# A four-layer graph network: edge ranges from samples and turned by TensorE, and normalization steps on ScalarE

**Profiler page.** One profiled execution on the slowest core, in us unless ns is written; L12 is line 12 of the kernel. 1 busy time (PEld: TensorE's weight loads), 2 busy tenths in 40 slices (PEclk: granted clock), 3 DMA queues, 4 the chain that ended last, 5 costly groups with the idle time before them and its releaser, 6 DMA issues. The chain is left out here.

```text
span 1829.9 us, 43572 instructions
## 1 busy us (share of the span) xinstructions
PE 1443.3 (79%) x12367; PEld 1312.5 (72%) x12367; DVE 1358.2 (74%) x2872; ACT 944.8 (52%) x1850; POOL 542.4 (30%) x576
## 2 busy tenths in 40 slices
PE   0079976999999983699999999869999799997000
PEld 0045556999999983698888888859999799996000
DVE  3199935999999978588888888846666577777165
ACT  0012245888888863477776777553444444444000
POOL 0300020000000011488788888740000000002384
PEclk9999998999999997799999999988999899999555
DMA  4100002333332200222222222100000000002222
GB/s 114 15 0 0 0 7 102 107 107 109 107 107 107 108 24 0 106 91 93 90 91 94 92 88 93 39 1 1 0 0 0 1 0 0 0 0 47 42 66 63
DMA packets 63472, 96.65 MB, mean 53 GB/s; under 512 B 25879, under 2 KB 37678, under 8 KB 63428
## 3 DMA queue, kind: packets, MB, share of 16 engines
q1 hardware_dynamic: 55028, 92.31, 14.7%
q0 software_dynamic: 4800, 3.59, 0.9%
q10 hardware_dynamic: 3600, 0.23, 0.1%
HBM read 89.25 MB, written 6.82 MB: 52 GB/s over the span
## 5 line engine op out<-in xcount | busy, mean ns | idle before, releaser
L1085 PE MATMUL sums<-hs,kept 125*125 125x260 f32 x2500 | 387.3, 296 | 0.8 <-ACT kept L1111 0.8
L1599 POOL TENSOR_TENSOR second<-message,first 128x520 fp32r<-128x520 f32 x250 | 343.2, 1388 | 130.0 <-ACT first L1762 128.5
L1085 PEld LDWEIGHTS sums<-hs,kept 125*125 125x125 f32 x2500 | 323.2, 189 | 1.1 <-issue 1.1
L1111 ACT CAST kept<-dense 125x500 fp32r<-125x500 f32 (+1 forms) x350 | 186.0, 532 | 233.1 <-PE dense L1074 233.1
L1034 DVE TENSOR_TENSOR arena<-ids,node_pairs 128x1000 bf16<-128x1000 bf16 (+1 forms) x300 | 215.4, 761 | 93.1 <-PE dense L1074 88.3
L1382 PE MATMUL edge_rows<-hs,from_target 125*128 125x256 f32 x1250 | 280.3, 307 | 0.0
L1336 ACT ACTIVATE first<-edge_rows,scale 128x256 fp32r<-128x256 f32 x525 | 237.2, 478 | 28.1 <-PE edge_rows L1382 25.5
L1668 DVE TENSOR_TENSOR message<-edge_rows,scale 128x520 f32<-128x520 f32 (+1 forms) x325 | 215.5, 672 | 44.6 <-PE edge_rows L1864 41.0
L1289 DVE SCALAR_TENSOR_TENSOR second<-edge_rows,scale,first 128x256 fp32r<-128x256 f32 x525 | 234.9, 477 | 16.7 <-ACT first L1336 14.0
L1864 PE MATMUL edge_rows<-hs,from_target 125*128 125x260 f32 x1250 | 229.5, 305 | 1.2
L1762 ACT CAST first<-message 128x520 fp32r<-128x520 f32 x250 | 156.4, 627 | 116.6 <-DVE message L1668 114.2
(11 more groups left out here) (188 smaller groups left out, 2573.2 us busy)
## 6 DMA issues: line engine op xcount, KB each, us to landing
arena<-rows_dram SPq DMA_DIRECT2D x100, 406.2 KB
arena<-rows_dram SPq DMA_DIRECT2D x100, 375.0 KB
targets_dram<-hx SPq DMA_DIRECT2D x25, 127.0 KB
x_sb<-in_x SPq DMA_DIRECT2D x1, 3125.0 KB
out_dram<-x_sb SPq DMA_DIRECT2D x5, 625.0 KB
w_sb<-in_w SPq DMA_DIRECT2D x4, 256.0 KB
dst_w<-in_dst ACTq DMA_DIRECT2D x25, 9.0 KB, 1.7
src_w<-in_src SPq DMA_DIRECT2D x25, 9.0 KB, 1.7
```

The source lines that it names most:

```text
L1085: last = pe.matmul(sums[slot][:, 0:FX], kept[(slot + g) % 2][:, b, :], m["hs"][:, part, i + b, :], start=i + b == 0 and part == 0, stop=i ...
L1111: act.copy(kept[(slot + g) % 2][:, 0:n, :], dense[(slot + g) % 2][:, 0:n * P].rearrange("p (b n) -> p b n", n=P)).then_inc(block_kept, 1)
L1599: pool.tensor_tensor(second[:, p, 0:wide], message[:, p, 0:wide], first[:, p, 0:wide].bitcast(F32), ALU.subtract).then_inc(seconds, 1)
```

**Timings so far.**

| | before |
|---|---|
| median of three runs | 1831.39 us (1830.02 to 1834.67) |
| the profiled execution | 1831.61 us, span 1829.9 us |
| first window load issued / first sort step | 47.3 us / 93.95 us |
| TensorE, VectorE, ScalarE, GpSimd busy over the span | 79%, 74%, 52%, 30% |
| the same from 400 to 500 us (weighted layer) | 98%, 95%, 86%, 7% |
| the same from 900 to 1000 us (attention layer) | 96%, 88%, 71%, 81% |

**Reference program.**

```python
edge_index = jnp.stack([src, dst])
x = _layernorm(x + _L0_gnn_ref(x, src, dst, edge_weight, kernel, bias))      # sum of w * (x@W)[dst] by src, relu
x = _layernorm(x + _L1_gnn_ref(x, edge_index, W, a_l, a_r))                  # graph attention, 4 heads
x = _layernorm(x + _L2_gnn_ref(x, edge_index, node_vec, W, b))               # hypergraph: by dst, then by src
x = _layernorm(x + _L3_gnn_ref(x, edge_index, weight, attn_l, attn_r))       # softmax over heads, one edge a node

def _L0_gnn_ref(x, edge_row, edge_col, edge_vals, kernel, bias):
    h = x @ kernel
    msgs = edge_vals[:, None] * h[edge_col]
    agg = jax.ops.segment_sum(msgs, edge_row, num_segments=N)
    return jax.nn.relu(agg + bias)
...
def _layernorm(x, axis=-1, eps=1e-05):
    m = jnp.mean(x, axis=axis, keepdims=True)
    v = jnp.var(x, axis=axis, keepdims=True)
    return (x - m) / jnp.sqrt(v + eps)
```

**Patch.** The first part samples dst: of the sorted list only every 25th edge is compared with the bounds, all 25 bounds in one operation, and a window starts at the sampled edge at or before the tile's first. The loads of x, the weights and the small tensors move behind the window loads. A window is loaded as 18 rows of 128 edges, seven tiles to a group of partitions, on three queues, in two parts (14 and 11 tiles); VectorE casts it and TensorE turns it so that edges lie along the partitions. The arithmetic of the second part runs after the second sorted tile. The second part of the change moves work to ScalarE: in the weighted layer four buckets a tile are taken whole by ScalarE instead of two by ScalarE and two by VectorE, and in the weighted and the attention layer ScalarE writes the normalized rows as new * inv + (-mean * inv).

```diff
-            for j in range(TILES):
-                vec.wait_ge(made, 6 + j)
-                vec.tensor_scalar(less, dst_f, float(P * j), None, ALU.is_lt, ALU.add,
-                                  accum_out=below[:, j:j + 1]).then_inc(made, 1)
+            vec.tensor_copy(dst_f, dst_i[:, :].rearrange("p (k s) -> p k s", s=STEP)[:, :, 0]).then_inc(made, 1)
+            vec.tensor_tensor(less, dst_f.rearrange("p (o k) -> p o k", o=1).to_broadcast([P, TILES, SAMPLES]),
+                              bounds.rearrange("p (j o) -> p j o", o=1).to_broadcast([P, TILES, SAMPLES]),
+                              ALU.is_lt).then_inc(made, 1)
+            vec.tensor_reduce(below, less, AX.X, ALU.add).then_inc(made, 1)
...
-            sync.dma_start(m["x"][:, :, :], d["x"].rearrange("(t p) f -> p t f", p=P)).then_inc(loaded, 16)
...
-            sync.wait_ge(loaded, 16 * 12)
...
-        def load_windows(eng, tile, name, landed):
-            with eng.Fori(0, TILES) as j:
-                start = eng.value_load(m["starts"][0:1, at(j)], min_val=0, max_val=E - WIN)
-                eng.dma_start(tile[:, at(j), :],
-                              d[name][bass.ds(start, WIN)].rearrange("(p o c) -> p o c", p=128, o=1)
-                              ).then_inc(landed, 16)
+PARTS = ((0, 14), (14, TILES))
+TO_LOAD = {"sync": ((0, 5), (14, 18)), "scalar": ((5, 10), (18, 22)), "gpsimd": ((10, 14), (22, TILES))}
+        def load_windows(eng, name):
+            for k, (start, stop) in enumerate(TO_LOAD[name]):
+                for j in range(start, stop):
+                    group, r = divmod(j, 7)
+                    at_edge = eng.value_load(m["starts"][0:1, j:j + 1], min_val=0, max_val=E - WIN)
+                    for key in ("src", "dst", "ew"):
+                        eng.dma_start(windows[key][CH * r:CH * r + CH, group, :],
+                                      d[key][bass.ds(at_edge, WIN)].rearrange("(c p) -> c p", p=128)
+                                      ).then_inc((pool_in if name == "gpsimd" else win_in)[k], 16)
...
+            to_float(0)
+            prepare(0)
...
-            in_pairs(vec, sort_tile)
+            sort_tile(0, 0, True)
+            to_float(1)
+            sort_tile(1, 1, True)
+            prepare(1)
+            with vec.Fori(0, TILES // 2 - 1) as pair:
+                sort_tile(2 * pair + 2, 0, True)
+                sort_tile(2 * pair + 3, 1, True)
+            sort_tile(TILES - 1, 0, False)
...
+            def spread(k):
+                for key in ("ew", "src", "dst"):
+                    for group in ((0, 1), (2, 3))[k]:
+                        rows_of = min(7 * CH, CH * (TILES - 7 * group))
+                        first = CH * 7 * (group - 2 * k)
+                        last = pe.transpose(edges[k][key][:, first:first + rows_of],
+                                            as_float[key][0:rows_of, group, :], m["ident"][0:rows_of, 0:rows_of])
+                last.then_inc(spread_out, 1)
...
+    def scale(self, act, j):
+
+        act.wait_ge(self.rooted, j + 1)
+        act.activation(self.shift[:, :], self.less_mean[:, :], ACT.Copy, scale=self.inv[:, :]
+                       ).then_inc(self.shifted, 1)
+        act.wait_ge(self.shifted, j + 1)
+        act.activation(self.m["x"][:, at(j), :].rearrange("p o f -> p (o f)"), self.new, ACT.Identity,
+                       bias=self.shift[:, :], scale=self.inv[:, :]).then_inc(self.step, 1)
...
-WHOLE0 = ((6, 18), (12, 23))
+WHOLE0 = ((4, 11, 17, 23), ())
...
-        fin_at = dict(zip([6, 8, 9, 11, 14], range(fin.parts - 1))) | {18: fin.parts - 1}
+        fin_at = dict(zip([6, 8, 9, 11, 14], range(fin.parts - 1)))
...
+                    if last is not None and i == 18:
+                        fin.scale(act, last)
...
-        fin_at = {0: {4: (0,), 5: (1,), 8: (2, 3, 4), 11: (5,)},
-                  1: {4: (0, 1), 5: (2, 3), 8: (4, 5, 6), 11: (7,)}}[kind]
+        fin_at = {0: {4: (0,), 5: (1,), 8: (2, 3, 4)}, 1: {4: (0, 1), 5: (2, 3), 8: (4, 5, 6)}}[kind]
...
+                    if last is not None and u == 10:
+                        fin.scale(act, last)
```

More of the change, by code:

```diff
@@ L43 @@
 ARENA = 5000
+STEP = 25
+SAMPLES = GEN // STEP
+PARTS = ((0, 14), (14, TILES))
+TO_LOAD = {"sync": ((0, 5), (14, 18)), "scalar": ((5, 10), (18, 22)), "gpsimd": ((10, 14), (22, TILES))}
 MAGIC = 12582912.0
@@ L108, in load_and_starts @@
         dst_i = ctx.enter_context(nc.sbuf_tensor("dst_i", [P, GEN], I32))
-        dst_f = m["arena"][0:P, 0:GEN]
-        less = m["arena"][0:P, GEN:2 * GEN]
-        below = m["arena"][0:P, 2 * GEN:2 * GEN + TILES]
+        dst_f = m["arena"][0:P, 0:SAMPLES]
+        bounds = m["arena"][0:P, 32:32 + TILES]
+        less = m["arena"][0:P, 64:64 + TILES * SAMPLES].rearrange("p (j k) -> p j k", k=SAMPLES)
+        below = m["arena"][0:P, 600:600 + TILES]
         grid = ctx.enter_context(nc.sbuf_tensor("grid", [128, 128], I32))
+        bounds_i = ctx.enter_context(nc.sbuf_tensor("bounds_i", [128, TILES], I32))
         rowi = ctx.enter_context(nc.sbuf_tensor("rowi", [128, 1], I32))
@@ L116, in load_and_starts @@
         block = ctx.enter_context(nc.Block())
-        loads = 7 + 4
         @block.sync
@@ L121, in _ @@
             sync.dma_start(dst_i[:, :], d["dst"].rearrange("(p c) -> p c", c=GEN)).then_inc(dst_in, 16)
-            sync.dma_start(m["x"][:, :, :], d["x"].rearrange("(t p) f -> p t f", p=P)).then_inc(loaded, 16)
[L123 to L130, removed]
-            sync.wait_ge(loaded, 16 * 12)
         @block.gpsimd
         def _(pool):
+            pool.iota(bounds_i[:, :], [[P, TILES]], base=0, channel_multiplier=0).then_inc(iotas, 1)
+            pool.memset(m["ones"][:, :], 1.0).then_inc(iotas, 1)
             pool.iota(grid[:, :], [[1, 128]], base=1, channel_multiplier=0).then_inc(iotas, 1)
             pool.iota(rowi[:, :], [[1, 1]], base=1, channel_multiplier=1).then_inc(iotas, 1)
-            pool.memset(m["ones"][:, :], 1.0).then_inc(iotas, 1)
             pool.memset(m["minus_half"][:, :], -0.5)
@@ L156, in _ @@
             vec.wait_ge(summed, 1)
-            vec.tensor_scalar(first[:, :], total[:, :], float(E - WIN), None, ALU.min).then_inc(made, 1)
-            vec.wait_ge(made, 7 + TILES)
-            vec.tensor_copy(m["starts"][:, 0:TILES], first[:, :]).then_inc(made, 1)
+            vec.tensor_scalar(first[:, :], total[:, :], float(STEP), -float(STEP), ALU.mult, ALU.add
+                              ).then_inc(made, 1)
+            vec.wait_ge(made, 7)
+            vec.tensor_scalar(m["starts"][:, 0:TILES], first[:, :], 0.0, float(E - WIN), ALU.max, ALU.min)
@@ L194, in sb @@
             return ctx.enter_context(nc.sbuf_tensor(name, shape, dt))
-        win_in = sem("win_in")
-        weights_in = sem("weights_in")
-        iotas = sem("iotas")
+        win_in = [sem(f"win_in{k}") for k in range(2)]
+        pool_in = [sem(f"pool_in{k}") for k in range(2)]
+        loaded = sem("loaded")
+        spread_out = sem("spread_out")
         calc = sem("calc")
         step = sem("step")
-        consts = sem("consts")
         tile_hot = sem("tile_hot")
@@ L211, in build_table @@
         stored = sem("stored")
-        src_i = sb("src_w", [128, TILES, CH], I32)
-        dst_i = sb("dst_w", [128, TILES, CH], I32)
-        starts_i = sb("starts_i", [128, TILES], I32)
+        windows = {name: sb(f"{name}_w", [7 * CH, 4, 128], dt) for name, dt in
+                   (("src", I32), ("dst", I32), ("ew", F32))}
+        as_float = {name: sb(f"{name}_f", [7 * CH, 4, 128]) for name in ("src", "dst")}
+        as_float["ew"] = windows["ew"]
         starts_f = sb("starts_f", [128, TILES])
@@ L218, in build_table @@
         tile_of = sb("tile_of", [128, TILES, CH], BF16)
-        t1, t2, t3 = (sb(f"t{n}", [128, TILES, CH]) for n in (1, 2, 3))
+        t1, t2, t3, t4 = (sb(f"t{n}", [128, TILES, CH]) for n in (1, 2, 3, 4))
         raw = sb("raw", [128, PAY, TILES, TILES], BF16)
@@ L249, in build_table @@
         turn = ctx.enter_context(nc.psum_tensor("turn", [128, 2, 1024], BF16))
-        block = ctx.enter_context(nc.Block())
-        placed_at = []
-        def load_windows(eng, tile, name, landed):
-            with eng.Fori(0, TILES) as j:
-                start = eng.value_load(m["starts"][0:1, at(j)], min_val=0, max_val=E - WIN)
-                eng.dma_start(tile[:, at(j), :],
-                              d[name][bass.ds(start, WIN)].rearrange("(p o c) -> p o c", p=128, o=1)
-                              ).then_inc(landed, 16)
+        spare = [ctx.enter_context(nc.psum_tensor(f"spare{i}", [128, 512], F32)) for i in range(2)]
@@ new lines, in build_table @@
+        in_part = [CH * (stop - start) for start, stop in PARTS]
+        edges = [{"src": out[1][:, 0:in_part[0]], "dst": out[1][:, in_part[0]:2 * in_part[0]],
+                  "ew": spare[0][:, 0:in_part[0]]},
+                 {"src": spare[1][:, 0:in_part[1]], "dst": spare[1][:, in_part[1]:2 * in_part[1]],
```

(117 more changed lines are left out.)

36 lines of the change are left out of this document (9 added, 27 removed).

**Forecast.** The prediction took a serial chain to bound the start and nearly full engines the layers: 1831.4 - 53 (start, net of the sort) - 0 (weighted layer) - 10 (attention layer) = 1768 us, range 1750 to 1787 us.

**Outcome.** New time over old: 0.9706, so faster.

The kernel took 1778.24 us (median of 4, 1777.78 to 1778.83) against 1831.87 us for the kernel before on the same chip: a ratio of 0.9706, 95% interval 0.9689 to 0.9723, 53.6 us less. The profiled execution has a span of 1776.9 us against 1829.9 us.

What follows compares the result with a forecast made beforehand.

Steps and rivals of the forecast that it cites:

- the start: Before the first sort step: a serial chain sets the pace; the sort would begin near 34 us, a gain of 60.
- Begin of the window loads: At the start: windows should begin near 8.6 us instead of 47.3 us.
- the work after they land: At the start: casting, turning and arithmetic for 14 tiles take about 8 us.
- The term for the queues: Window loads: at most 15 on a queue at the old 1.3 us each, hence 8 to 19 us plus 2 us landing.
- One link of the chain: At the start: VectorE counts dst against 25 thresholds, and the windows start only after that, at 47.3 us.
- What the sort gives back: In the sort: the second part's arithmetic falls where VectorE is already full and gives back about 7 us.
- The weighted layer: VectorE loses about 1.4 us a tile, ScalarE gains about 1.6 us and stands near 97%; counted as nothing.
- The way to a slower kernel that the prediction feared: Weighted layer: ScalarE waits for the root, holding back TensorE; 3 us a tile, 75 us more, 1843 us; slower: chance 0.02.
- The attention layer: Normalization holds VectorE 1.1 us a tile, ScalarE has room at 71%; removing it returns 0.4 us a tile, 10 us.

**Why the prediction was right in its total and wrong in the attention layer.**

**The main cause of the gain is the start**, as predicted, and it was worth more than the whole gain: with the new start alone the kernel took 1773.7 us, 58.7 us less than the 1832.4 us of the kernel before on that chip. The prediction put the first sort step near 34 us, with a gain of 60 us; it came at 27.0 us instead of 93.95, a gain of 67 us. Begin of the window loads (forecast 8.6 us, measured 7.6) and the work after they land (8 us, measured 7.1) were close. The term for the queues was too large: "8 to 19 us plus a landing of 2 us", of which the sum took about 17 us in all. Measured were 12.3 us from the first issue to the end of the wait. Its upper end carried the old 1.3 us a load over to loads that now share one read of the window's start among three and cost 0.7 us each.

One link of the chain was misread. The prediction had VectorE's 25 counts set the time at which the windows start. In the kernel before, the counts were done and the starts ready at 20.8 us, and VectorE then sat idle for 25.6 us until the program block ended with the loads of x and the weights:

```profile
20.63 0.17 DVE L159 CAST starts<-first 1x25 int32<-1x25 f32 x1
46.38 0.43 DVE L277 MEMSET arena<- 128x450 bf16 x1 [25.58 <-PEq L102]
```

The forecast of the windows' begin came out near all the same, because the change moves those loads too and the prediction counted that in. The two had to come together. With x and the weights loaded ahead of the windows as before, and all else new, the kernel took 1817.3 us: the sampled starts were ready at 7.3 us and waited 39.6 us for those loads. The other way round, with the loads moved and the old counts kept, the windows would begin some 14 us later than now, by an estimate from the times at which the starts are ready (20.8 and 6.5 us); that was not run. Turning the windows with TensorE was no part of the gain: without it, with short rows of 72 bytes, it took 1774.5 us.

**What the sort gives back** was forecast as 7 us and measured as 5.1 us. The step was right: VectorE is busy throughout there (100 of the 100 us from 50 to 150 us), so the arithmetic for the last 11 windows, 3.8 us, and their casts lengthen the sort by about their length.

**The weighted layer** was forecast unchanged, one nearly full engine for another. It went from 372.8 to 372.2 us; VectorE fell to 89% and ScalarE rose to 93%, less than the 97% forecast. The way to a slower kernel that the prediction feared, ScalarE held up by GpSimd's root at bucket 18 of this layer, did not come about: ScalarE never sat idle for the root between the layer's first and last gather, and only once, for the last tile behind it (3.8 us).

**The attention layer is the step that failed.** The prediction said that VectorE's normalization of 1.1 us a tile was a load whose removal would return 0.4 us a tile, 10 us in all, and that ScalarE had room. The layer grew by 9.5 us, 0.4 us a tile, with the sign turned. Two things were wrong. The 1.1 us were not the operation's own length: it takes 0.41 us where GpSimd's operations are short, so the other 0.7 us come from GpSimd's second parts beside it (subtractions of 128x520 elements that keep what the rounding of the messages leaves). And VectorE's load was not what a tile waited for. Against the kernel with the new start alone, over 360 us of the layer, VectorE's busy time fell from 318 to 301 us, and TensorE's fell with it, from 345 to 337 us. What grew was TensorE's wait for VectorE's one-hots, comparisons of 1,536 or 1,664 columns, half of which TensorE then turns; these are the rows of that turning, with the new start alone and with the whole change:

```profile
L1882 PE MATMUL turn<-identb,arena 125*128 125x125 bf16 x512 | 42.2, 220 | 11.2 <-DVE arena L1688 10.3
...
L1898 PE MATMUL turn<-identb,arena 125*128 125x125 bf16 x506 | 41.6, 219 | 18.4 <-DVE arena L1700 18.4
```

In the old order the one-hot that follows the normalization begins 0.2 us ahead of GpSimd's next run, as the timeline of the kernel with the start alone shows in one tile:

```profile
827.00 1.01 DVE L779 TENSOR_SCALAR x_sb<-w_sb,mean_f,inv_f 125x256 f32 x1
...
829.15 0.64 DVE L1688 TENSOR_SCALAR arena<-arena,row 125x1664 bf16<-125x1664 bf16 x1
...
829.36 4.47 POOL L1659 TENSOR_TENSOR second<-message,first 128x520 fp32r<-128x520 f32 x3 [0.19 <-ACT first L1822]
...
830.08 0.50 PE L1882 MATMUL turn<-identb,arena 125*128 125x125 bf16 x6
```

With the whole change the same one-hot begins inside GpSimd's run, and TensorE waits for it:

```profile
828.15 5.77 POOL L1671 TENSOR_TENSOR second<-message,first 128x520 fp32r<-128x520 f32 x4 [0.77 <-ACT first L1835]
...
829.05 0.86 DVE L1700 TENSOR_SCALAR arena<-arena,row 125x1664 bf16<-125x1664 bf16 x1
...
830.04 0.50 PE L1898 MATMUL turn<-identb,arena 125*128 125x125 bf16 x6 [0.28 <-DVE arena L1700]
```

Over the 360 us TensorE sat idle ahead of these transposes for 18.4 us instead of 10.3, and the one-hots of a tile took 3.87 us instead of 3.48. That 0.39 us a tile is nearly the 0.38 us by which a tile grew (9.5 us / 25). Removing the normalization from both engines left the layer at 447.0 us, and giving it to both at 444.0 us, so it was not the amount of work on either engine, and either half of the move (the step taken from VectorE, or added on ScalarE) was enough to slow the layer. With GpSimd's second parts cut from 520 to 16 columns the layer took 414.5 us with the old normalization and 417.2 us with the new one, each from a single execution: 8 of the 11 us were gone.

The Trainium skill, in "SBUF — State Buffer", section "Who interferes with whom", says that VectorE in its two-port modes and GpSimd lock each other out of a shared port pair for a whole instruction, while a VectorE operation with one SBUF input outside these modes is not touched. The traces agree on both sides: the one-hots take 0.61 to 0.65 us on average with GpSimd nearly idle and up to 1.71 us beside its long operations, while the scalings that read PSUM, with one input from SBUF, take 0.695 us with GpSimd busy and 0.697 us with it nearly idle. In which mode the one-hots ran, no row shows.

So it is shown that most of the loss needs GpSimd's long operations; that it comes by way of the one-hots is argued from the sizes above. What stays open: which shift in the order first pushes the one-hots into GpSimd's runs (the added 0.15 us negated mean alone did not: 435.1 us), how much of the 8 us is GpSimd's own place between ScalarE and TensorE, and what makes up the last 2.7 us. VectorE's wait for ScalarE's exponentials is a candidate for these: with GpSimd's operations short it is still 4.4 us in 200 us with ScalarE's step, and no such wait stands in the trace without it. Moving ScalarE's step behind the exponentials, with GpSimd's operations long, took that wait away and yet made the layer 6 us longer, with one-hots of 4.30 us a tile.

The total landed near the forecast (1778 against 1768 us) in part by luck, because two errors of opposite sign met: 9 us too little for the start with its price in the sort, and some 20 us too much for the attention layer. The move of work to ScalarE did not pay: the kernel with the new start alone took 1773.7 us.

**What to carry to other kernels.**

At a serial start, ask first what the block's end waits for: a faster computation of an address gains nothing while bulk loads that nobody needs yet stand ahead of the loads that use it, and small loads like these (9 KB) are best counted by what each costs its queue (issue and read of the start), not by their row length. An operation that takes longer here (1.1 us) than with its neighbour quiet (0.41 us) points at contention; what moving it away returns cannot be read from its measured length, as other operations may then meet the same neighbour. Before work is moved off an engine, look at which wait the bottleneck has for that engine: here VectorE got lighter and TensorE waited longer. Two nearly full engines that traded work left the weighted layer where it was.

**What the runs showed of the hardware that was not expected.**

Issuing a window of 9 KB as 128 rows of 72 bytes mostly cost SyncE's queue 0.33 to 0.40 us, and as 18 rows of 512 bytes mostly 0.28 to 0.35 us; both forms took 2.1 us a tile of three loads, so the row length hardly shows at this size.

A steady loop can settle into several rhythms. The attention layer's tiles, counted from one tile's reciprocal on VectorE to the next, alternate in pairs of 16.92 and 18.02 us in the kernel before, 17.50 and 18.29 us after the change, 17.96 and 17.98 us with the normalization left out, each repeated to about 0.03 us but for the last three, so less work gave a slower rhythm.
